# New slots for the carried items of a two-stage transformer kernel

### What is the reference?

```python
h = take(projection, x)                       # (4, 1024, 256)
h = h + attn(layernorm(h))
h = h + ffn(layernorm(h))

def attn(x):                                  # softmax over a distance-like score
    q, k, v = split_heads(x @ W_qkv + b_qkv)
    q_row_2 = max over heads of (sum |q|) ** 2;  k_col_2 = max over features of (sum over tokens |k|) ** 2
    denom = norm(q) * max over features of (sum over tokens |x|)
    sim = -(q_row_2 - 2 * q @ k.T + k_col_2) / denom
    return softmax(sim) @ v @ W_proj + b_proj

def bitlinear(x, W, b):                       # ternary weights, 8-bit rows
    Wq = clip(round(W / mean|W|), -1, 1) * mean|W|
    xq = clip(round(x * 127 / rowmax|x|), -128, 127) * rowmax|x| / 127
    return xq @ Wq.T + b

def ffn(x): return bitlinear(gelu(bitlinear(x, W1, b1)), W2, b2)
```

### Which lines change?

Three explicit tables, `FIRST` (round 0), `FULL` (rounds 1 and 2; round 2 without `gather`, `stats` and `norm`) and `LAST` (round 3), take the place of those that helper functions put together; nearly every item moves to another slot. The second half of `diag` becomes an item of its own instead of a part of `qrow`, and VectorE's part of `up` waits from tile 4 on for the `gq` four tiles earlier, whose rows of `hid` it overwrites. The arithmetic is the same.

```diff
--- before.py
+++ after.py
@@ -42,88 +42,79 @@
 
 def table(*rows):
 
-    items = {s: [] for s in range(SLOTS)}
+    items = {}
     for name, arg, s in rows:
-        items[s].append((name, arg))
+        items.setdefault(s, []).append((name, arg))
     return items
 
 
-def halves(name, slots):
...
 SPLITS = [("k", 0), ("q", 0), ("k", 1), ("q", 1)]
 
-H_ITEMS = table(("load", 0, 36), ("base", 0, 40))
-
-W_ITEMS = table(("wload", 0, 2), ("wabs", 0, 44), ("wsum", 0, 45), ("wsum", 1, 45),
-                ("tern", 0, 51), ("tern", 1, 53), ("wT", 0, 54), ("wT", 1, 55), ("wT", 2, 58), ("wT", 3, 59))
 W_NAMES = ("wload", "wabs", "wsum", "tern", "wT")
 R_NAMES = ("qa", "ka", "va", "stats", "norm", "xT", "gather", "q", "k", "v", "xsum", "sq", "sk", "absq", "diag", "qrow", "stat",
            "fold", "split", "stage")
 
-R_ITEMS = preparation(xT=(0, 0, 1, 1), q=((2, 3), (4, 5), (6, 7), (16, 17)),
-                      k=((18, 19), (22, 23), 27, 27), v=(46, 46, (47, 48), (49, 50)),
-                      xsum=2, sq=(6, 18), sk=(24, 28), absq=20, diag=28, qrow=(29, 30), stat=(37, 41),
-                      fold=42, split=(44, 45, 52, 55), stage=52)
-F_ITEMS = feed_forwards(proj=(8, 9, 10, 11, 12, 13, 14, 15), rstd=16,
-                        xq=(17, 18, 20, 21, 26, 32, 36, 40), xqT=(19, 20, 21, 24, 31, 34, 38, 42),
-                        up=(20, 21, 24, 25, 33, 36, 40, 44),
-                        gelu=((range(0, 4), 26), (range(4, 8), 45)),
-                        gq=(28, 31, 34, 38, 47, 50, 53, 56), gT=(31, 34, 38, 42, 51, 54, 57, 60),
-                        down=(32, 35, 39, 43, 52, 55, 58, 61), store=62)
-
-
-NEXT_FIRST = table(("gather", 0, 10), ("stats", 1, 18), ("norm", 1, 20))
-NEXT_ITEMS = table(("gather", 0, 1), ("stats", 1, 11), ("norm", 1, 14))
-
-FIRST_ITEMS = table(("stats", 0, 1), ("norm", 0, 2))
-R_FIRST = preparation(xT=(5, 5, 6, 6), q=((8, 9), (11, 12), (14, 15), (17, 18)),
-                      k=((20, 21), (23, 24), (26, 27), (29, 30)),
-                      v=((40, 41), (42, 43), (46, 47), (49, 50)),
-                      xsum=7, sq=(13, 19), sk=(25, 31), absq=22, diag=32, qrow=(33, 34), stat=(36, 37),
-                      fold=38, split=(39, 40, 46, 48), stage=50)
-F_LAST = feed_forwards(proj=(8, 9, 10, 11, 12, 13, 14, 15), rstd=16,
-                       xq=(17, 18, 20, 22, 26, 31, 34, 38), xqT=(18, 20, 22, 24, 30, 33, 36, 39),
-                       up=(20, 21, 23, 25, 31, 34, 37, 40), gelu=((range(0, 4), 26), (range(4, 8), 42)),
-                       gq=(28, 30, 33, 36, 44, 47, 50, 53), gT=(29, 32, 35, 38, 46, 49, 52, 55),
-                       down=(30, 33, 36, 39, 47, 50, 53, 56), store=57)
+
+FULL = {
+    0: [("xT", 0)], 1: [("xT", 1)], 3: [("xT", 2)], 4: [("xT", 3)], 5: [("qa", 0), ("q", 0)],
+    6: [("ka", 0), ("k", 0)], 7: [("proj", 0)], 8: [("proj", 1)], 9: [("proj", 2)],
+    10: [("proj", 3), ("proj", 4)], 11: [("proj", 5), ("proj", 6)], 12: [("proj", 7)],
+    13: [("qa", 1), ("rstd", 0), ("load", 0), ("xq", 0)], 14: [("q", 1)], 15: [("qa", 2), ("xq", 1)],
+    16: [("q", 2), ("xqT", 0), ("xq", 2)], 17: [("up", 0)], 18: [("xqT", 1)], 20: [("xq", 3), ("xqT", 2)],
+    21: [("xq", 4), ("up", 1)], 22: [("xqT", 3), ("up", 2)], 23: [("up", 3), ("xq", 5)],
+    24: [("gelu", range(0, 4)), ("k", 1), ("qa", 3), ("q", 3)], 25: [("gq", 0), ("k", 2), ("k", 3)],
+    29: [("sk", 1), ("sq", 0)], 30: [("sk", 0), ("gq", 1), ("sq", 1)], 31: [("xqT", 4), ("diag", 0)],
+    32: [("gT", 0)], 33: [("gq", 2), ("down", 0)], 34: [("gT", 1)], 35: [("down", 1), ("gq", 3)],
+    36: [("stat", 0)], 37: [("absq", 0), ("xsum", 0), ("v", 0)],
+    38: [("xqT", 5), ("xq", 6), ("qrow", 0), ("xq", 7)], 39: [("qrow", 1)], 40: [("gT", 2)], 41: [("up", 4)],
+    42: [("up", 5)], 43: [("gT", 3), ("base", 0)], 44: [("diag", 1), ("down", 2), ("xqT", 6)], 45: [("up", 6)],
+    46: [("xqT", 7), ("stat", 1), ("down", 3), ("up", 7), ("gelu", range(4, 8))],
+    47: [("gq", 4), ("v", 1), ("fold", 0), ("v", 2)], 48: [("split", ("k", 0)), ("gq", 5), ("split", ("q", 0))],
+    49: [("split", ("k", 1)), ("gT", 4), ("stage", 0), ("gather", 0)], 52: [("gq", 6)],
+    54: [("gT", 5), ("gq", 7)], 55: [("va", 3)], 56: [("v", 3)], 57: [("down", 4), ("stats", 1)],
+    58: [("gT", 6)], 59: [("split", ("q", 1)), ("down", 5)], 60: [("gT", 7)], 62: [("norm", 1)],
+    63: [("down", 6), ("down", 7), ("store", 0)],
+}
+
+
+FULL_2 = {s: [it for it in its if it[0] not in ("gather", "stats", "norm")] for s, its in FULL.items()}
+
+
+FIRST = {
+    0: [("stats", 0), ("norm", 0), ("xT", 0), ("xT", 1)], 2: [("wload", 0)], 6: [("xT", 2)], 7: [("xT", 3)],
+    8: [("qa", 0)], 9: [("gather", 0), ("q", 0)], 10: [("qa", 1)], 11: [("q", 1)], 12: [("qa", 2)],
+    13: [("q", 2)], 14: [("qa", 3)], 15: [("q", 3)], 16: [("ka", 0)], 17: [("k", 0), ("load", 0)],
+    18: [("ka", 1), ("stats", 1)], 19: [("k", 1)], 20: [("absq", 0), ("sq", 0), ("ka", 2), ("k", 2)],
+    21: [("xsum", 0), ("ka", 3)], 22: [("k", 3)], 23: [("qrow", 0)], 24: [("qrow", 1), ("sq", 1)],
+    25: [("norm", 1)], 28: [("base", 0), ("wabs", 0)], 29: [("sk", 0)], 30: [("sk", 1)], 32: [("diag", 0)],
+    33: [("stat", 0)], 34: [("wsum", 0)], 35: [("diag", 1)], 39: [("wsum", 1)],
+    40: [("stat", 1), ("fold", 0), ("split", ("k", 0))], 41: [("va", 0)], 42: [("v", 0)], 43: [("tern", 0)],
+    47: [("split", ("q", 0)), ("tern", 1)], 48: [("stage", 0)], 49: [("va", 1)], 50: [("v", 1)],
+    51: [("wT", 0)], 52: [("wT", 1)], 53: [("split", ("k", 1)), ("wT", 2)], 54: [("va", 2)],
+    55: [("split", ("q", 1)), ("v", 2)], 56: [("wT", 3)], 57: [("va", 3)], 58: [("v", 3)],
+}
+
+
+LAST = {
+    9: [("proj", 0)], 10: [("proj", 1)], 11: [("proj", 2)], 12: [("proj", 3)], 13: [("proj", 4)],
+    14: [("proj", 5)], 15: [("proj", 6)], 16: [("proj", 7)],
+    22: [("rstd", 0), ("load", 0), ("xq", 0), ("xq", 1)], 23: [("xqT", 0), ("xqT", 1)],
+    24: [("xq", 2), ("up", 0)], 25: [("up", 1), ("xq", 3)], 26: [("xqT", 2)], 27: [("xq", 4)], 28: [("xqT", 3)],
+    29: [("up", 2), ("up", 3), ("xqT", 4), ("gelu", range(0, 4))],
+    30: [("gq", 0), ("up", 4), ("gq", 1), ("gT", 0)], 31: [("xq", 5)], 32: [("gT", 1)],
+    33: [("down", 0), ("gq", 2)], 34: [("xqT", 5)], 36: [("xq", 6)], 38: [("gq", 3)], 40: [("up", 5)],
+    41: [("xqT", 6)], 45: [("xq", 7)], 46: [("base", 0)], 49: [("xqT", 7)],
+    50: [("gT", 2), ("up", 6), ("up", 7), ("down", 1), ("gT", 3), ("gelu", range(4, 8))],
+    51: [("down", 2), ("down", 3)], 53: [("gq", 4), ("gq", 5)], 54: [("gT", 4), ("gq", 6)], 55: [("gT", 5)],
+    56: [("down", 4), ("gq", 7)], 57: [("gT", 6)], 58: [("down", 5)], 59: [("gT", 7)], 60: [("down", 6)],
+    61: [("down", 7)], 62: [("store", 0)],
+}
 
 PRE_ITEMS = table(("stats", 0, 0), ("norm", 0, 0), *[("xT", u, 0) for u in range(4)], ("gather", 0, 0),
                   ("q", 0, 1), ("k", 0, 1), ("xsum", 0, 1), ("q", 1, 1), ("k", 1, 1), ("q", 2, 1), ("sq", 0, 1),
                   ("k", 2, 1), ("sk", 0, 1), ("q", 3, 1), ("k", 3, 1), ("sq", 1, 1),
                   ("sk", 1, 1), ("v", 0, 1), ("absq", 0, 1), ("diag", 0, 1), ("v", 1, 1), ("qrow", 0, 2), ("qrow", 1, 2),
+                  ("diag", 1, 2),
                   ("stat", 0, 2), ("stat", 1, 2), ("fold", 0, 2), ("v", 2, 2), ("v", 3, 2),
                   ("split", SPLITS[0], 3), ("split", SPLITS[1], 3), ("stage", 0, 3),
                   ("split", SPLITS[2], 4), ("split", SPLITS[3], 4))
@@ -142,26 +133,25 @@
 FIRST_HALF = ("qa", "ka", "va")
 
 
-def plan(*tables):
+def plan(items_by_slot):
 
     items, first, n = [], {}, 0
     for s in range(SLOTS):
-        here = [it for table in tables for it in table[s]]
-        for it in here:
-            if it[0] in FIRST_HALF:
+        items.append(items_by_slot.get(s, []))
+        for it in items[s]:
+            name, arg = it
+            if name in FIRST_HALF:
                 first[it] = n
-            if it[0] in UNITS_OF:
-                assert first.get((it[0] + "a", it[1]), n) == n
+            if name in UNITS_OF:
+
+                assert first.get((name + "a", arg), n) == n
                 first[it] = n
-                n += UNITS_OF[it[0]]
-        items.append(here)
+                n += UNITS_OF[name]
     return items, first, n
 
 
 
-ROUNDS = {-1: plan(PRE_ITEMS), 0: plan(FIRST_ITEMS, R_FIRST, W_ITEMS, H_ITEMS, NEXT_FIRST),
-          1: plan(R_ITEMS, F_ITEMS, H_ITEMS, NEXT_ITEMS),
-          2: plan(R_ITEMS, F_ITEMS, H_ITEMS), 3: plan(F_LAST, H_ITEMS), 4: plan(TAIL_ITEMS)}
+ROUNDS = {-1: plan(PRE_ITEMS), 0: plan(FIRST), 1: plan(FULL), 2: plan(FULL_2), 3: plan(LAST), 4: plan(TAIL_ITEMS)}
 assert all(kind[2] % 2 == 0 for kind in ROUNDS.values())
 
 
@@ -982,19 +972,15 @@
                                              apply_absolute_value=True))
                 elif name == "diag":
                     step.wait()
-                    for c in range(4):
+                    if arg == 1:
+                        dve.wait_ge(unit_free, base + first[("qrow", 1)] + 1)
```

(9 more changed lines are left out.)

### What did one profiled run look like?

One profiled execution on the slowest core, in us unless ns is written; L12 is line 12 of the kernel. 1 busy time (PEld: TensorE's weight loads), 2 busy tenths in 40 slices (PEclk: granted clock), 3 DMA queues, 4 the chain that ended last, 5 costly groups with the idle time before them and its releaser, 6 DMA issues.

```text
span 925.7 us, 11807 instructions
## 1 busy us (share of the span) xinstructions
PE 722.7 (78%) x4308; PEld 265.3 (29%) x4308; DVE 485.7 (52%) x1091; ACT 571.5 (62%) x602; POOL 167.4 (18%) x156
## 2 busy tenths in 40 slices
PE   0750699999799989859999889589999777984464
PEld 0320222233233323223333223133242222323122
DVE  5684024355425767765343769637036374413895
ACT  0000578777687777656877687378878858780222
POOL 4320031052021200700011103500102034001110
PEclk9995699999899999979999999799999798997666
DMA  4106946085735341822870705336646045111001
GB/s 131 45 11 154 223 116 102 14 128 193 134 67 99 55 60 21 140 87 52 191 132 5 111 1 94 73 104 118 170 65 110 5 75 86 26 46 24 1 0 46
DMA packets 31874, 76.78 MB, mean 83 GB/s; under 512 B 12608, under 2 KB 14272, under 8 KB 31296
## 3 DMA queue, kind: packets, MB, share of 16 engines
q1 hardware_dynamic: 27648, 66.50, 36.2%
q0 software_dynamic: 3072, 8.39, 3.8%
q10 hardware_dynamic: 1088, 1.05, 0.4%
HBM read 49.69 MB, written 21.76 MB: 77 GB/s over the span
## 4 chain that ended last, share of the span: by engine, by line
PE 46%; DVE 17%; ACT 14%; issue 5%; DMA 5%; POOL 4%; SPq 2%; DVEq 0%; ACTq 0%; POOLq 0%
PE o_ps L511 17%; PE s_ps L561 13%; ACT probs L616 11%; PE m_ps L436 4%; PE m_ps L467 3%; PE m_ps L497 2%; DVE hid L1116 2%; ACT hid L602 2%; POOL h L774 2%; DVE sg L1074 2%; PE m_ps L445 2%; PE m_ps L482 1%; DMA parts_dram<-work 1%; DMA qh<-parts_dram 1%; DVE hid L1078 1%
## 5 line engine op out<-in xcount | busy, mean ns | idle before, releaser
L616 ACT ACTIVATE probs<-s_ps 128x1024 f32<-128x1024 f32 x512 | 492.4, 1026 | 231.0 <-PE s_ps L561 230.9
L511 PE MATMUL o_ps<-probs,vs 128*32 128x512 f32 x2048 | 280.8, 621 | 0.6 <-ACT probs L616 0.6
L561 PE MATMUL s_ps<-qh,kh 64*128 64x512 f32 x1024 | 212.8, 474 | 80.9 <-ACT probs L616 42.4
L561 PEld LDWEIGHTS s_ps<-qh,kh 64*128 64x128 f32 x1024 | 85.5, 190 | 242.6 <-ACT probs L616 186.0
L436 PE MATMUL m_ps<-xT,wqkv 128*128 128x512 f32 x128 | 66.7, 628 | 1.3 <-DVE xT L949 0.8
L511 PEld LDWEIGHTS o_ps<-probs,vs 128*32 128x32 f32 x2048 | 40.8, 109 | 86.9 <-issue 85.4
L960 DVE TENSOR_SCALAR qk<-m_ps,bqk 128x512 f32<-128x512 f32 x32 | 23.8, 749 | 75.0 <-PE m_ps L436 75.0
L822 POOL TENSOR_TENSOR h<-h,b_row 128x256 f32<-128x256 f32 x32 | 25.5, 796 | 193.0 <-DVE xq L1079 193.0
L497 PE MATMUL m_ps<-w2T,gqT 128*128 128x256 bf16 x256 | 37.8, 296 | 26.9 <-DVE gqT L1126 22.9
L602 ACT ACTIVATE hid<-hid 128x1024 f32<-128x1024 f32 x32 | 31.8, 1047 | 42.5 <-DVE hid L1116 42.5
L1116 DVE SCALAR_TENSOR_TENSOR hid<-m_ps,sx,b_row 128x512 f32<-128x512 f32 x64 | 45.2, 745 | 21.4 <-PE m_ps L482 21.3
(11 more groups left out here) (116 smaller groups left out, 667.7 us busy)
## 6 DMA issues: line engine op xcount, KB each, us to landing
parts_dram<-work SPq DMA_DIRECT2D x32, 512.0 KB
qh<-parts_dram SPq DMA_DIRECT2D x96, 128.0 KB
kh<-parts_dram SPq DMA_DIRECT2D x32, 256.0 KB
kh<-parts_dram SPq DMA_DIRECT2D x32, 128.0 KB
attn<-o_sb SPq DMA_DIRECT2D x64, 64.0 KB
a_div<-inv_dram SPq DMA_DIRECT2D x64, 64.0 KB, 2.3
out_h<-h SPq DMA_DIRECT2D x4, 1024.0 KB, 6.9
kh<-parts_dram SPq DMA_DIRECT2D x32, 112.0 KB
```

The source lines that it names most:

```text
L511: last = nc.tensor.matmul(o_ps[32 * hh:32 * hh + 32, og % 2, :], vs[og // HALVES % 2][:, j, hh, :], probs[:, s % 2, hh, :], start=(j == 0) ...
L561: last = nc.tensor.matmul(s_ps[:, n % 2, a, :], kh[g % 2][r, p, j * P:(j + 1) * P], qh[g % 2][r, p, half * HALF:(half + 1) * HALF], start= ...
L616: nc.scalar.activation(probs[:, s % 2, 2 * p:2 * p + 2, :], s_ps[:, n % 2, :, :], ACT.Exp).then_inc(exp_done, 1)
```

### How fast was the old version?

| | |
|---|---|
| time, median of 3 runs | 931.71 us (930.18 to 932.64) |
| the profiled execution | 927.41 us, span 925.7 us |
| mean granted TensorE clock | 0.913 |
| TensorE busy (matmul) | 722.7 us, 78% |
| ScalarE busy | 571.5 us, 62%; exponentials 512 x 1,026 ns |
| VectorE busy | 485.7 us, 52% |
| GpSimd busy | 167.4 us, 18% |
| first and last exponential start | 99.2 us, 829.5 us |

### What happened to the run time?

Change in run time: -4.0%.

The changed kernel took 892.97 us (median of 4 runs, 889.86 to 894.96) against 930.94 us before: a ratio of 0.9602, 95% interval 0.9546 to 0.9658. The profiled execution took 893.31 us, span 891.6 us, at a mean granted clock of 0.920.

What follows compares the result with a forecast made beforehand. TensorE was taken to set the pace between the first and last softmax exponential, losing time where carried items wait for other engines. Gains of 18 + 8 + 9 - 3 = 32 us off 931.7 gave 900 us, between 880 and 924.

Steps and rivals of the forecast that it cites:

- `load`'s gathers on GpSimd: Rounds 1 and 2: gathers ahead of the root delay `fold`, `gT` copy and `down`; moving `load` returns some 18 us.
- Round 3 gives 8 us: Two round 3 stretches, TensorE idle 6.4 and 6.6 us behind VectorE's chain; spreading the work saves 8 of 13 us.
- Smaller holes in rounds 0 to 2: Smaller losses of TensorE time in rounds 0 to 2; filling them should give about 9 us.
- `proj` at slot 7 and the full slot 46: `proj` one slot earlier, against late-normalised attention output, and slot 46 with five TensorE units: about 3 us lost.
- The strongest way to be slower: Split at slot 49 and `sums` inversion at 50 stall VectorE, rounds 0-2 lose 10 us each: about 940 us, chance 0.12.

### Why was the prediction right?

The prediction was 900 us, 880 to 924; the kernel took 893.0 us, 38 us less than before instead of 32. **The main cause is that TensorE, which works through its carried items in order, no longer waits for two things: for ScalarE while that computes four gelus between two table loads (six waits, 21.7 us in all, are gone), and for VectorE behind `fold`, which GpSimd held up in rounds 1 and 2 (two waits of 10.8 and 10.7 us for the `gT` copy are gone; all waits for that copy fell from 22.9 to 6.2 us).** The shorter waits for the exponential, of 1.1 us or less, fell from 20.7 to 11.0 us as well, and those for the `xqT` copy from 7.0 us to none. Some 25 us of new waits (14.9 at the starts of rounds 2 and 3, and 13.6 in round 0, where 3.6 stood before) took part of it back. In all TensorE's idle time between the first and the last exponential fell from 85.7 to 55.7 us. That the sum came within 7 us of the measured time is partly luck: round 3 gave 10 us more than was put down for it, and the new waits took some 25 us where the prediction had 3. Point by point:

- *`load`'s gathers on GpSimd hold up the root that `fold` needs, `fold`, the `gT` copy and TensorE; moving them gives back 18 of 21.5 us.* The size was right, the cause half right. With `load` alone moved in the old kernel 10 us came back (920.7 us); with `base` moved too, 18.6 (912.0 against 930.6 us). The other half was GpSimd's addition of `base`, 4.5 us long, which with `load` moved held a VectorE operation of 0.17 us for 4.12 us until it ended. The row of the trace before showed it, 5.08 us for an operation on 16 columns, and the prediction passed over it. In the changed kernel `load` can go back to slot 36 without loss (893.4 us), since `fold` now stands eleven slots behind `stat`; the addition of `base` ends 18 us before `fold` begins (385.20 and 403.29 us in round 1).

  The Trainium skill, page "SBUF — State Buffer", section "Who interferes with whom", says that VectorE in its two-port modes, which `tensor_scalar` can take, and GpSimd lock each other out for a whole instruction. The trace agrees: the `tensor_scalar` waited until GpSimd's addition ended, 0.03 us apart, while a reciprocal that started inside the same addition took 0.25 us. In which mode the operation ran isn't in the trace.
- *Round 3 gives 8 us, because quantising, copies and `down` follow one another through VectorE.* This step failed in size and, for the larger part, in cause: round 3 gave 18.4 us. Its waits for ScalarE went from 17.2 us, 12.1 of them at its two gelu batches, to 3.4, and those for the `xqT` copy, which are VectorE's part, from 6.5 to none. Of the 6.4 and 6.6 us of idle time that the prediction read, 3.9 and 6.05 were a wait at a gelu batch and 2.4 and none a wait for VectorE. At such a batch TensorE stood for 6.05 us and then ran the values product of the slot in 1.93 us instead of 1.06; the granted clock of the two stretches was 0.80, and the prediction took them for a VectorE matter although VectorE was busy for only 11.6 and 8.5 us of 25 there. With the TensorE items moved away from one such batch in round 3 and one each in rounds 1 and 2 of the changed kernel, the waits for ScalarE rose from 11.0 to 30.7 us and the time to 928.4 us. In round 3, where hardly anything else changed, 6.7 us of wait cost 6.0 us of time; the other batch of round 3 wasn't tried. In rounds 1 and 2 the loss of 13.3 and 15.7 us was more than the old batches had cost, since the wait was 6.5 us where it had been 2.4: VectorE's work on the moved items was late too (4.5 and 4.7 us more of waits for the `gT` copy), and TensorE's own work took about 4 us longer at a lower granted clock (0.96 and 0.94 instead of 0.99 and 0.97).
- *Smaller holes in rounds 0 to 2 give 9 us.* The waits for ScalarE fell by 5.1, 6.6 and 5.9 us in rounds 0, 1 and 2, about twice what was put down. Round 0 still grew by 1.7 us, because of the new wait for VectorE told below.
- *`proj` at slot 7 and the full slot 46 take back 3 us.* Neither did: TensorE's wait for `proj`'s input is one wait of 12 us in both traces, in the tail, and around slot 46 of round 1, from 390 to 412 us, TensorE was busy for 21.2 of 22 us.
- *The strongest way to be slower, VectorE standing at a split and at the `sums` inversion while the next round starts late.* It happened, at a lower price. VectorE's and TensorE's rows of the changed kernel, from round 0 and from round 1:

```profile
239.58 0.35 DVE L1126 RECIPROCAL sums<-sums 128x32 f32<-128x32 f32 x1 [23.10 <-DMA sums<-o_sb]
240.54 1.04 PE L413 MATMUL m_ps<-ident_bf,h 128*128 128x128 bf16 x8 [13.62 <-DVE vn L955]
...
419.39 0.69 DVE L1012 CAST work<-qk 128x1024 fp32r<-128x1024 f32 x1 [4.44 <-DMA parts_dram<-work]
425.00 0.35 DVE L1126 RECIPROCAL sums<-sums 128x32 f32<-128x32 f32 x1 [3.06 <-DMA sums<-o_sb]
```

  In round 0 SyncE issues the staging transfers, which bring the next sequence's q and k, at slot 48, ahead of that of `sums`, and VectorE waits 23.1 us for `sums`, TensorE 13.6 us for VectorE. The transfer of `sums` wasn't issued later than before (127 us behind the first exponential; before, 128). New is that `wT` stands at slots 51 and 52 instead of 54 and 55, so that TensorE soon needs the bank that VectorE frees only behind the inversion. In round 1 VectorE stands for 4.4 us at the split and for 3.1 us at the inversion. Rounds 2 and 3 start late by 6.8 and 8.1 us. The chain of the changed kernel there shows the staging as what ended last (start us, us, what):

```profile
430.84 1.80 SPq L651
...
441.44 11.30 DMA qh<-parts_dram
452.79 1.22 PE s_ps L551 x4
```

  With `fold` and two splits moved ahead of the quantising in rounds 1 and 2, and nothing else, the time fell to 884.3 us, so the order of VectorE's work there cost about 9 us of what the tables had won. The waits at the two starts fell by 10.6 us and those for the `gT` copy by 5.8; new waits for `gq` took 6.4. The loss in round 0 is read from the waits and the tables alone; it wasn't tried.

### What carries over to other kernels?

Where an engine takes a side queue in order, look for what it waits for, not for how busy the engines are: put work whose inputs are ready next to every stretch in which another engine goes away (a table switch and a batch of gelus), and several slots between a producer on a slow engine and its consumer. A short operation whose row is twenty times its usual length has a cause of its own: look for the row of another engine that ends with it. After a gain of this kind look at the ends of the rounds, because the transfers that were hidden behind the old waits now end last.

### What did the runs show of the hardware?

- GpSimd's `tensor_tensor` on 128x2048 (4.5 us) held a VectorE `tensor_scalar` on 128x16 for 4.12 us in one run, and for 5.08 us (with a shorter GpSimd row just ahead) and 4.51 us in another; unheld, these lines took 0.17, 0.23 and 0.17 us. A reciprocal that started inside the same addition took 0.25 us and wasn't held.
- TensorE's granted clock was lower around the idle time of a gelu batch: in a stretch of 9 us with 2.36 us of matmul it was 0.70, and a group of eight values matmuls that takes 1.06 us took 1.93 us behind the wait, 1.8 times as long; the clock's two levels are 2.4 and 1.2 GHz. From 761 to 767 us of the changed kernel, at a gelu batch with TensorE busy for 5.25 of 6 us, it was 1.00.
- A switch of ScalarE's table and back cost 1.28 us each way, with no further gap: the exponentials end at 760.32 us, the load starts at 760.34, the gelus at 761.63, the second load at 765.55 and the next exponential at 766.84.
